# Exponential tiles on VectorE made one group ahead in all attention groups but the first, channel mixing one block per group, whole quartets of value products

## The edit

The groups of all query blocks are counted through as k = 0 to 15. In every group but the first VectorE makes six head tiles: the four heads of the last key tile and two of the one before it. Their scores are made, read and turned into exponentials during group k - 1, into one of two sets of buffers, so that they are there when group k begins. The four tiles of the last key tile are multiplied as one quartet in unit 7, the other two together with the last pair of ScalarE's exponentials as another quartet at the group's end. Channel mixing is spread: in each group of the first three query blocks one 512-column block of one step (key and ReLU, gate, value), and in the first three groups of the last query block one block of the projection, in parts of one, two and one tiles. Two value copies go from ScalarE to VectorE. The diff is cut; lines that only go away are left out, except for the constants, since they stand above.

```diff
-    PAIRS = 2 * NKT - 3
-    UNITS = NKT - 1
-    VTILES = ((NKT - 1, 0), (NKT - 1, 1), (NKT - 1, 2), (NKT - 2, 2), (NKT - 2, 3), (NKT - 1, 3))
+    KV, KM = NKT - 1, NKT - 2
+    VTILES = ((KV, 0), (KV, 1), (KV, 2), (KV, 3), (KM, 0), (KM, 1))
     NV = len(VTILES)
+    PAIRS = 2 * NKT - NV // 2
+    GROUPS = NQ * G
+    V_UNITS = (1, 3, 4, 6, 8, 9)
+    V_FIRST = (5, 6, 7, 9, 11, 12)
+    V_VALUES = 7
+    MIX_UNIT, MIX_FIRST = 11, 14
...
-        v_exp = [wkv_in[:, c * VW:(c + 1) * VW] for c in range(2)]
+        v_exp = [[wkv_in[:, (2 * i + c) * VW:(2 * i + c + 1) * VW] for c in range(2)] for i in range(2)]
...
+            def exps(n):
+                act.wait_ge(S["scores_mm"], n + 1)
+                if n >= 8:
+                    act.wait_ge(S["pv_mm"], products_at(n - 8) + 1)
                 b = 2 * (n % 3)
                 act.activation(pair_probs[:, 2 * (n % 8):2 * (n % 8) + 2, :], psum[:, b:b + 2, :], ACT.Exp,
                                scale=math.log(2.0) / UNIT).then_inc(S["exps_done"], 1)
+            for k in range((NQ - 1) * G):
+                for n in range(pairs_before(k), pairs_before(k + 1)):
+                    exps(n)
+                    if k // G == 1 and n == pairs_before(k + 1) - 2:
+                        exp_r(k % G)
...
+            def copy_v(j):
+                dve.wait_ge(S["v2_mm"], j + 1)
+                dve.tensor_copy(v_aug[:, TPC * j:TPC * (j + 1), :, 0:HD],
+                                bank[7].rearrange("p (t h d) -> p t h d", t=TPC, h=H)).then_inc(S["v_aug_ready"], 1)
+            def v_read(k, t):
+                c = t // 3
+                dve.wait_ge(S["v_scores"], NV * (k - 1) + t + 1)
+                if k > 1:
+                    dve.wait_ge(S["v_done"], 2 * (k - 2) + c + 1)
+                dve.tensor_scalar(v_bits[c][:, CH * (t % 3):CH * (t % 3 + 1)], bank[6 + k % 2], EXP_BIAS, 0.0,
+                                  ALU.add, ALU.max).then_inc(S["v_read"], 1)
+            def v_split(k, c):
+                dve.wait_ge(S["v_read"], NV * (k - 1) + 3 * (c + 1))
+                dve.wait_ge(S["v_done"], 2 * (k - 1) + c)
+                step(dve.tensor_scalar(v_mant.bitcast(i32), v_bits[c], 0x7fffff, 0x3f800000, ALU.bitwise_and, ALU.bitwise_or))
+                settle()
+                step(dve.tensor_scalar(v_bits[c], v_bits[c], 0x7f800000, None, ALU.bitwise_and))
+            def v_term(i):
+                settle()
+                step(dve.scalar_tensor_tensor(v_sum, v_sum if i else v_mant, EXP_POLY[i], v_mant, ALU.add, ALU.mult))
+            def v_scale(k, c):
+                settle()
+                if k > 1:
+                    dve.wait_ge(S["pv_mm"], NKT * (k - 1))
+                dve.scalar_tensor_tensor(v_exp[k % 2][c], v_sum, EXP_POLY[3], v_bits[c].bitcast(fp32), ALU.add, ALU.mult).then_inc(S["v_done"], 1)
+            def mix_step(k):
+                r, g = divmod(k, G)
+                if r == 0:
+                    relu(g)
+                if r == 1:
+                    gate(g)
+                if r == 2:
+                    mixing_v(g)
+                if r == 3:
+                    finish(g)
+            def first_group():
+                copy_v(2)
+                dve.wait_ge(q_in[1], 16 * (NB - 1))
+                shift_rows(1, slice(0, T))
+                copy_v(3)
+                dve.wait_ge(q_rest_in, 16 * (NB - 1))
+                shift_rows(0, slice(CH, T))
+                for t in range(3):
+                    v_read(1, t)
+                v_split(1, 0)
+                v_term(0)
+                v_read(1, 3)
+                dve.wait_ge(q_in[2], 16 * (NB - 1))
+                shift_rows(2, slice(0, T))
+                v_term(1)
+                v_read(1, 4)
+                v_term(2)
+                v_read(1, 5)
+                dve.wait_ge(q_in[3], 16 * (NB - 1))
+                shift_rows(3, slice(0, T))
+                for j in range(NC):
+                    dve.wait_ge(k_first_in[j], 16 * (NB - 1))
+                for g in range(1, G):
+                    dve.wait_ge(k_in[g], 16 * (NB - 1))
+                v_scale(1, 0)
+                v_split(1, 1)
+                v_term(0)
+                mix_step(0)
+            def group(k):
+                v_term(1)
+                v_read(k + 1, 0)
+                v_term(2)
+                v_read(k + 1, 1)
+                v_scale(k, 1)
+                v_read(k + 1, 2)
+                v_split(k + 1, 0)
+                v_term(0)
+                v_read(k + 1, 3)
+                v_term(1)
+                v_read(k + 1, 4)
+                v_term(2)
+                v_read(k + 1, 5)
+                v_scale(k + 1, 0)
+                v_split(k + 1, 1)
+                v_term(0)
+                mix_step(k)
+                divide(k // G, k % G)
+            first_group()
+            wide = dve.value_load(flag[0:1, 0:1], min_val=0, max_val=1)
             divide(0, 0)
...
+            for k in range(1, (NQ - 1) * G):
+                group(k)
...
+            def acc_ready(k):
+                pe.wait_ge(S["acc_free"], k + 1)
+                if k:
+                    pe.wait_ge(S["v_read"], NV * k)
+                    r, g = divmod(k - 1, G)
+                    if r == 0:
+                        pe.wait_ge(S["relu_ready"], g + 1)
+                    if r == 1:
+                        pe.wait_ge(S["fe_ready"], g + 1)
+                    if r == 2:
+                        pe.wait_ge(S["z_ready"], g + 1)
+                    if r == 3:
+                        pe.wait_ge(S["x1_ready"], NC + g + 1)
+            def value(k, kt, h, p):
+                return pe.matmul(bank[6 + k % 2][32 * h:32 * h + HD + 1, :], v_aug[:, kt, HG * (k % G) + h, :], p,
+                                 start=(kt == 0), stop=(kt == (KM if k else KV)))
+            def attend(k, kt):
+                n = pairs_before(k) + 2 * kt
+                if k == 0 and kt == 0:
                     pe.wait_ge(S["v_aug_ready"], 2)
+                if k == 0 and kt == 2 * TPC:
                     pe.wait_ge(S["v_aug_ready"], 3)
+                if k == 0 and kt == 3 * TPC:
                     pe.wait_ge(S["v_aug_ready"], 4)
+                pe.wait_ge(S["exps_done"], n + 2)
                 if kt == 0:
+                    acc_ready(k)
                 for h in range(HG):
+                    mm = value(k, kt, h, pair_probs[:, (2 * n + h) % 16, :])
                 mm.then_inc(S["pv_mm"], 1)
+            def attend_v(k):
+                pe.wait_ge(S["v_done"], 2 * k)
+                for t in range(HG):
                     kt, h = VTILES[t]
+                    mm = value(k, kt, h, v_exp[k % 2][t // 3][:, CH * (t % 3):CH * (t % 3 + 1)])
+                mm.then_inc(S["pv_mm"], 1)
+            def attend_mixed(k):
+                n = pairs_before(k) + PAIRS - 1
+                pe.wait_ge(S["exps_done"], n + 1)
+                for t in range(HG, NV):
                     kt, h = VTILES[t]
+                    value(k, kt, h, v_exp[k % 2][t // 3][:, CH * (t % 3):CH * (t % 3 + 1)])
+                for h in range(2, HG):
+                    mm = value(k, KM, h, pair_probs[:, (2 * n + h - 2) % 16, :])
                 mm.then_inc(S["pv_mm"], 1)
+            def score(k, kt, h, b):
+                r, g = divmod(k, G)
+                rows = slice(HR * h, HR * (h + 1))
+                return pe.matmul(bank[b], k_stack[rows, g, P * kt:P * (kt + 1)],
+                                 q_stack[rows, g, r * CH:(r + 1) * CH], start=True, stop=True)
+            def v_scores(k, t):
                 kt, h = VTILES[t]
                 if t == 0:
+                    pe.wait_ge(S["acc_free"], k + 1)
+                    if k == 1:
+                        pe.wait_ge(S["v_aug_ready"], NC)
+                    if k < G:
+                        pe.wait_ge(k_in[k], 16 * (NB - 1))
+                        pe.wait_ge(S["shifted"], k + 1 + (k > 1))
+                    if k == G:
+                        pe.wait_ge(S["shifted"], G + 1)
                 else:
+                    pe.wait_ge(S["v_read"], NV * (k - 1) + t)
+                score(k, kt, h, 6 + k % 2).then_inc(S["v_scores"], 1)
...
+            def project_tile(b, j, t):
+                k = TPC * j + t
+                pe.matmul(bank[b][:, P * t:P * (t + 1)], yT[:, P * k:P * (k + 1)], wo1[:, :], start=True, stop=False)
+                mm = pe.matmul(bank[b][:, P * t:P * (t + 1)], buf_b[:, P * k:P * (k + 1)], ident[:, :], start=False, stop=True)
+                if t == TPC - 1:
+                    mm.then_inc(S["proj_mm"], 1)
...
+            def mix_half(b, w, j, half, done):
+                if half == 0:
+                    pe.matmul(bank[b], mix[:, w, 0, :], xnT[:, 1 + CH * j:1 + CH * (j + 1)], start=True, stop=False)
                 else:
+                    pe.matmul(bank[b], mix[:, w, 1, :], xnT[:, CH * j:CH * (j + 1)], start=False, stop=True).then_inc(done, 1)
+            def channel_mix(k, i):
```

(169 more changed lines are left out.)

211 lines of the change are left out of this document (11 added, 200 removed).

## The computation

```python
xn = _layernorm(x, axis=-1)
# attention, 16 heads of 8
q, k, v = (heads(q), heads(k), heads(v))
att = jnp.einsum('bhqd,bhkd->bhqk', q, k) * scale
att = jax.nn.softmax(att, axis=-1)
y = jnp.einsum('bhqk,bhkd->bhqd', att, v)
attn = y.transpose(0, 2, 1, 3).reshape(b, t, c) @ w_out
# channel mixing
r = jax.nn.sigmoid(jnp.einsum('btc,dc->btd', xr, W_r))
k = jnp.einsum('btc,dc->btd', xk, W_k)
k_act = jnp.square(jax.nn.relu(k))
mixing = r * jnp.einsum('btc,dc->btd', k_act, W_v)
x = x + attn + mixing
```

## Where the time went without the edit

| | |
|---|---|
| median of three runs | 643.11 us (642.28 to 644.09) |
| the profiled execution | 642.31 us, span 640.5 us |
| TensorE matmul busy | 535.2 us (84%) |
| ScalarE busy | 518.8 us (81%) |
| VectorE busy | 425.2 us (66%) |
| exponentials on ScalarE (L589) | 476 instructions, 34.3 us of idle time before them |

### Profiler output for the unedited kernel

How to read it: one execution, slowest core, us unless ns; L and a number is a source line. 1 busy time by engine, 2 the same in 40 slices (tenths; PEclk the granted TensorE clock), 3 DMA queues, 4 the chain that set the end, 5 groups by cost and what they waited for, 6 DMA issues and landing times.

```text
span 640.5 us, 10972 instructions
## 1 busy us (share of the span) xinstructions
PE 535.2 (84%) x3941; PEld 177.0 (28%) x3942; DVE 425.2 (66%) x537; ACT 518.8 (81%) x669; POOL 64.4 (10%) x85
## 2 busy tenths in 40 slices
PE   6958999477989898988888888788888788788887
PEld 6437898432212122211111111111111111112222
DVE  6899981562030325129697887869797877968596
ACT  2354666055999999999999998999999899998684
POOL 6471434210000000000000000000000000000000
PEclk9997999686999999999999999999999999999899
DMA  9514553205200000000000000000000000000000
GB/s 214 196 48 98 154 154 87 66 21 135 44 3 3 3 4 4 2 4 2 5 1 6 1 5 2 5 5 1 5 2 6 1 7 2 3 6 17 20 20 16
DMA packets 23411, 22.04 MB, mean 34 GB/s; under 512 B 6317, under 2 KB 17071, under 8 KB 23362
## 3 DMA queue, kind: packets, MB, share of 16 engines
q1 hardware_dynamic: 22114, 19.25, 12.0%
q0 software_dynamic: 1248, 2.14, 1.0%
HBM read 12.51 MB, written 5.19 MB: 28 GB/s over the span
## 4 chain that ended last, share of the span: by engine, by line
PE 36%; ACT 27%; issue 17%; DVE 14%; DMA 3%; POOL 2%; ACTq 0%; SPq 0%; POOLq 0%; DVEq 0%
ACT probs L589 26%; PE psum L1231 11%; PE psum L1236 5%; PE psum L1293 4%; DVE region_q L917 4%; PE psum L1057 3%; PE psum L1066 3%; DVE region_q L904 3%; POOL routed L450 2%; DVE region_q L911 2%; PE psum L1310 2%; PE psum L1265 1%; PE psum L1067 1%; DVE stats L629 1%; DMA buf_b<-moe 1%
## 5 line engine op out<-in xcount | busy, mean ns | idle before, releaser
L589 ACT ACTIVATE probs<-psum 128x1024 f32<-128x1024 f32 x476 | 445.2, 1055 | 34.3 <-PE psum L1293 34.0
L1231 PE MATMUL psum<-probs,v_aug 128*9 128x512 f32 x1856 | 244.5, 599 | 59.7 <-ACT probs L589 56.7
L917 DVE SCALAR_TENSOR_TENSOR region_q<-region_q 128x1536 f32<-128x1536 f32 x72 | 126.3, 1754 | 1.2
L1293 PE MATMUL psum<-region_k 32*128 32x512 f16 x952 | 119.8, 387 | 4.0 <-ACT probs L589 2.1
L904 DVE TENSOR_SCALAR region_q<-psum 128x512 int32<-128x512 f32 x72 | 49.1, 682 | 27.4 <-PE psum L1265 27.2
L1231 PEld LDWEIGHTS psum<-probs,v_aug 128*9 128x9 f32 x1856 | 27.6, 88 | 138.7 <-ACT probs L589 129.7
L1293 PEld LDWEIGHTS psum<-region_k 32*128 32x128 f16 x952 | 28.3, 91 | 132.3 <-ACT probs L589 93.2
L926 DVE SCALAR_TENSOR_TENSOR wkv_in<-region_q 128x1536 f32<-128x1536 f32 x24 | 42.2, 1758 | 0.8
L505 ACT ACTIVATE v_aug<-psum,b 128x128 f32<-128x128 f32 x92 | 26.3, 368 | 17.1 <-PE psum L1057 14.5
L857 DVE STREAM_TRANSPOSE y_work<-psum 128x512 f32<-128x512 f32 x15 | 10.7, 713 | 39.4 <-PE psum L1236 27.5
L1236 PE MATMUL psum<-wkv_in,v_aug 128*9 128x512 f32 x144 | 36.1, 601 | 0.0
(11 more groups left out here) (173 smaller groups left out, 465.3 us busy)
## 6 DMA issues: line engine op xcount, KB each, us to landing
region_q<-in_expert_w SPq DMA_DIRECT2D x23, 256.0 KB, 2.7
region_k<-wkv_in SPq DMA_DIRECT2D x18, 128.0 KB, 2.7
region_q<-in_expert_w SPq DMA_DIRECT2D x1, 2048.0 KB
routed<-pad SPq DMA_DIRECT2D x1, 1518.0 KB, 12.3
buf_b<-routed SPq DMA_DIRECT2D x23, 64.0 KB, 2.0
xs<-in_x SPq DMA_DIRECT2D x4, 256.0 KB, 3.6
xn<-y_work SPq DMA_DIRECT2D x60, 16.0 KB
out<-xs SPq DMA_DIRECT2D x3, 256.0 KB, 2.3
```

The source lines that it names most:

```text
L589: act.activation(pair_probs[:, 2 * (n % 8):2 * (n % 8) + 2, :], psum[:, b:b + 2, :], ACT.Exp, scale=math.log(2.0) / UNIT).then_inc(S["exps ...
L917: step(dve.scalar_tensor_tensor(v_sum, v_sum if i else v_mant, EXP_POLY[i], v_mant, ALU.add, ALU.mult))
L1231: mm = pe.matmul(bank[6 + g % 2][32 * h:32 * h + HD + 1, :], v_aug[:, kt, HG * g + h, :], pair_probs[:, (2 * n + h) % 16, :], start=(kt == ...
L1293: mm = pe.matmul(bank[2 * (n % 3) + h % 2], k_stack[rows, g, P * kt:P * (kt + 1)], q_stack[rows, g, r * CH:(r + 1) * CH], start=True, stop ...
```

## Expected

ScalarE's exponentials were taken to set the pace, with TensorE close behind. The terms -8.3 - 8.6 - 5 - 1 + 2 + 3 + 4 gave -13.9, about -15 us with boundary waits: 628 us, range 618 to 638.

## Measured

Faster: a run takes 5.9% less time than it did.

The changed kernel takes 604.67 us, median of four runs (604.07 to 607.06), beside 642.69 us for the kernel before (642.1 to 644.09): a ratio of 0.9412, with a 95% interval of 0.9382 to 0.9443. That is 38 us, two and a half times what was forecast, and 13 us under the range. The profiled span is 602.5 us.

What follows compares the result with a forecast made beforehand.

Steps and rivals of the forecast that it cites:

- Nine pairs of exponentials less on ScalarE: VectorE takes six tiles in three more groups, so nine pairs of exponentials leave ScalarE: 8.3 us gained.
- One turn of products instead of two at a group's end: TensorE multiplies one quartet, not two half-filled ones; 0.15 of the 0.87 us wait stays: 8.6 us gained in twelve groups.
- The waits of 0.19 and 0.48 us inside a group: Three groups of the first block inherit the waits for VectorE's tiles, 0.7 us each: 2 us lost.
- Channel mixing as whole products: Two whole products in eight groups and one in four: 7 us against some 4 for small parts, 3 us lost.
- The gate's reciprocal: 3.35 us at the end of four groups delays the division, then tile reads on which TensorE waits: 4 us lost.
- Projections spread over three groups: No single burst; waits of 1.61, 4.54 us and two like them shrink to about 1 us per group: 5 us gained.
- The way to a slower kernel: Tile reads lag the scores, TensorE waits, fifteen groups take 30 us instead of 28.4: near 650 us; slower given 0.07.
- The waits above the usual one where a query block begins: Boundary waits above the usual one also go, taking the sum from -13.9 to about -15 us.
- two value copies on ScalarE: Two value copies leave ScalarE: about 1 us gained.

## Review

### Why the prediction was wrong: it overlooked where the extra work stands in TensorE's order

The main cause of the 38 us is that ScalarE, which sets the pace, hardly waits any more: its idle time before exponentials fell from 34.3 to 12.0 us, besides nine exponentials that it no longer makes. With place and whole quartets (both below) undone together, the kernel took 631.26 us and this idle time was 35.5 us again. So these two reasons account for the waits; a third, less well shown, lets the first one pay.

First, the place of the extra work. In the kernel before, whatever TensorE did beside its scores and value products stood behind the value products of a unit (one key tile of a group) and ahead of the next scores, for which ScalarE waits. The change calls it ahead of the value products, at the moment when TensorE has made its scores and waits 0.25 to 0.5 us of every 1.85 for exponentials. With the extra work put back behind the value products in groups 1 to 15, and nothing else changed, the kernel took 622.25 us instead of 604.67. The Trainium skill, TensorE: Matmul & The Clock Gate, section Step-by-step: what each phase is for, says that matmuls stay in program order. The rows of the changed kernel agree (next scores at 416.00, quartet at 416.33, the unit's value products at 417.19), and 17.6 us are what two orders of the same products differ by here.

Second, the whole quartets: the products of four heads, one in each of the four column strips of the accumulator bank. With three of VectorE's tiles in unit 7 and five products at the group's end, as before, the kernel took 615.91 us: the second turn of the four strips at the group's end makes ScalarE wait there, 0.85 us in each group of the third query block.

Third, VectorE's tiles made a group ahead. In the kernel before, VectorE's work of a group, TensorE's last products and the division followed one another and filled the 28.43 us of a group, with 0.4 us to spare. There the new place alone, in the old kernel, brought 1.8 us (641.42 against 643.17): the waits moved to the group's end, where TensorE now waited for VectorE. With 1.75 us of VectorE's work left out as well it brought 11.0 us (640.11 to 629.15). In the changed kernel the tiles are ready 4.5 us before their quartet. The pair of runs shows that VectorE's loop had kept the place from paying. That the tiles made ahead are what takes this loop out of the way in the changed kernel is read from the margin and not shown by a run; a kernel with everything changed but the tiles made ahead was not tried.

The steps of the prediction, one by one:

- Nine pairs of exponentials less on ScalarE, 8.3 us: right. With the extra work put back behind the value products and the quartets split again, the kernel stood 11.5 us under the kernel before, of which these and two copies are 9.4 by estimate.
- One turn of products instead of two at a group's end, 8.6 us in twelve groups: right in kind and size. Undone alone it cost 11.2 us in 15 groups, 0.75 in each on average.
- The waits of 0.19 and 0.48 us inside a group stay, and three more groups inherit them, 2 us. This is the step that failed. It took the waits for the price of the work, when they were the price of its place. With the place changed in the kernel before, and VectorE's work shortened so that it could pay, both waits were gone there too. In the changed kernel they are gone in all 15 groups: 0.67 us in twelve groups is 8 us that were not counted, and the 2 us were not paid.
- Channel mixing as whole products, 7 us of waits against 4 for the small parts of the kernel before. Too high, for the same reason: the first whole product of a group costs 0.68 us behind the value products and 0.15 ahead of them. The trace after shows 0.15 and 0.42 us in the four groups of the first block and 0.15 in the eight of the next two, 3.5 us.
- The gate's reciprocal delays the division and then TensorE, 4 us. The delay came, about 1.5 us (the division starts 3.8 us after its group's last exponential has begun, 2.3 in a group without the gate), and cost nothing: ScalarE's 27 exponentials in a row run without a break. The tiles still come ahead of their quartet there (last scaling ended at 302.97, quartet at 306.37).
- Projections spread over three groups, 5 us gained with about 1 us left in each. The trace after has 0.30 and 0.27 us in each. But the largest of the waits read from the kernel before, 4.54 us, was not the burst of projections on TensorE alone: TensorE stood 2.41 us of it waiting for VectorE's tiles, after VectorE had stood 4.96 us waiting for a projection, and the second turn of products behind that wait took 2.44 us, where it takes 1.46 elsewhere. The rows of VectorE and TensorE in the kernel before:

```profile
595.29 0.69 DVE L871 TENSOR_TENSOR xs<-xs,psum 128x512 f32<-128x512 f32 x1 [4.96 <-PE psum L1301]
...
601.37 0.60 PE L1236 MATMUL psum<-probs,v_aug 128*9 128x512 f32 x2 [2.41 <-DVE wkv_in L926]
...
601.82 2.44 PE L1236 MATMUL psum<-wkv_in,v_aug 128*9 128x512 f32 x4
```

With 1.75 us of VectorE's work left out of each group this wait fell from 4.54 to 1.55 us, without a projection being moved.

- The way to a slower kernel, tile reads that lag and stop TensorE in every group, did not come about. TensorE waits for such reads now and then (3.8 us in twelve waits between 290 and 480 us, 0.6 at the longest), but the longest break in ScalarE's work in an ordinary group is 0.42 us.
- The waits above the usual one where a query block begins are also gone, about 1 us. Half wrong: the smaller one (1.13 us) is gone, but where the last block begins 2.07 and 0.44 us stand in place of 2.16.

The terms that were kept or added and were not paid make 10 us of inside waits, 3.5 of mixing, 4 of the gate, 1.8 of group ends (0.15 us left to each of twelve) and 1.3 of projections (3 us left to them, 1.7 measured), about 20.5 of the 23 us by which the forecast of 628 missed. The start of the last block takes some 2 us off that. The rest, by estimate: ScalarE's busy time on exponentials fell by 11.5 us and not 8.3, for a reason that stays open, and in the first group breaks of 2.75 and 0.77 us around two value copies on ScalarE shrank to 0.74 and 0.48, 2.3 us where about 1 had been put down.

The Trainium skill, Perfetto Trace Analysis, section Optimization Strategy, asks of a gap on the engine that one optimizes which semaphore it waits on, what will update that, and how this can be made to start sooner. The prediction answered the first half, the next scores, and not the second: by changing places with the extra products the scores start 0.85 us sooner behind the exponentials (0.98 us instead of 1.83).

### What to carry to other kernels

When an in-order engine feeds the one that sets the pace, put the work that nobody waits for at the point where the feeder itself would wait, not between its wait and what the pacing engine waits for: the same instructions were worth 17.6 us by their order alone. Before pricing such work by the waits that it makes now, look at what stands ahead of it and behind it in the old and in the new program order. And expect such a reordering to pay only when no second loop is as long as the group: here it brought 1.8 us until VectorE's loop was loosened, and 11 after.

### What was not expected of the hardware

Where the last query block begins, TensorE issued nothing for 1.98 us, with no wait in the profile to explain it, and the next quartet then took 1.90 us instead of 1.04. The granted clock was 1.00 in the 2 us of that pause and 0.54 in the 3.5 us behind it, so most of that stretch ran at the lower level, 1.2 GHz.

The two rows of TensorE's timeline, and the windows (PEclk is the granted clock):

```profile
486.54 0.42 PE L1262 MATMUL psum<-region_k 32*128 32x512 f16 x4 [1.98 <-issue]
486.88 1.90 PE L1222 MATMUL psum<-probs,v_aug 128*9 128x512 f32 x8
```

```profile
core 0: us, PE busy (x) PEld busy (x) DVE busy (x) ACT busy (x) POOL busy (x), PEclk, DMA share, GB/s
484.50:486.50 2.00, 0.05 (x4) 0.00 (x0) 1.63 (x4) 0.41 (x1) 0.00 (x0) 1.00 0.01 4
486.50:490.00 3.50, 3.46 (x21) 0.48 (x25) 2.04 (x3) 2.58 (x3) 0.00 (x0) 0.54 0.08 16
```

The kernel before shows the like: behind TensorE's wait of 2.41 us in its last block the granted clock was 0.59 in the 4.1 us from 601.4 on, and there the second turn of products took its 2.44 us instead of 1.46. With that wait cut to 0.62 us, by leaving out part of VectorE's work, the clock stayed at 1.00 and the turn took 1.46.
